# Squares of the layer-norm statistics in buffers of their own, ahead of the gelus; weight dequantizing placed between the prologue groups

## The edit

The statistics function is split. emit_sq queues a tile's squares on ScalarE, into eight buffers: six in a free part of v_sb's space, two in xq's. In the third block xq is needed by the epilogue, so the seventh and the eighth square share sqscr512, and the eighth stays in the function with the matmuls. emit_sq for the next tile is called before the gelus of the present one; the matmuls keep their place. Apart from that, the dequantizing of the first two weight matrices, which stood behind the prologue, is now before its groups 0 and 2.

```diff
+        self.sqF1 = A("sqF1", [128, 6, 512], BF16, alias="v_sb", sub=48128)
+        self.sqX = A("sqX", [128, 2, 512], BF16, alias="xq")
...
-    for g in range(NT // 4):
-        emit_prologue_group(p, M, [g * 4 + k for k in range(4)], io["x_src"], "ln",
-                            [(M.xq4f1, k, f"xf1{k}") for k in range(4)], h0_consume)
-    h_qt_ready = [("ve", p.c("ve"))] * NQ
+    h_qt_ready = [None] * NQ
...
-    w_big[0] = prep_big(0, None, list(range(NF)))
-    w_lora[0] = prep_lora(0, None)
-    w_big[1] = prep_big(1, None, list(range(NF)))
-    w_lora[1] = prep_lora(1, None)
+    for g in range(NT // 4):
+        if g == 0:
+            w_lora[0] = prep_lora(0, None)
+            w_big[0] = prep_big(0, None, list(range(NF)))
+        elif g == 2:
+            w_big[1] = prep_big(1, None, list(range(NF)))
+            w_lora[1] = prep_lora(1, None)
+        emit_prologue_group(p, M, [g * 4 + k for k in range(4)], io["x_src"],
+                            "ln", [(M.xq4f1, k, f"xf1{k}") for k in range(4)],
+                            h0_consume)
+    h_qt_ready = [("ve", p.c("ve"))] * NQ
...
-    def emit_stats(k):
+    sq_gate = [None] * NF
+
+    def _sqb(oc, s):
+        if oc < 6:
+            return M.sqF1[:, oc, :]
+        if s < 2:
+            return M.sqX[:, oc - 6, :]
+        return M.sqscr512[:]
+
+    def emit_sq(k, s):
+        slot = k % 3
+        cur_evs = y1q[k][0]
+        hi = NF if s < 2 else 7
+        vs = {}
+        for oc in range(hi):
+            qw = [("ae", cur_evs[oc])]
+            if oc == 6 and s == 2:
+                if p.sqscr_gate:
+                    qw.append(p.sqscr_gate)
+            elif sq_gate[oc]:
+                qw.append(sq_gate[oc])
+            vs[oc] = p.add("scalar", lambda e, oc=oc, slot=slot, s=s:
+                           e.activation(_sqb(oc, s), M.ySB[:, slot, oc, :],
+                                        AF.Square), waits=qw, inc="ae")
+        return vs
+
+    def emit_stats_mm(k, sqvs, s):
...
-            qw = [("ae", cur_evs[oc])]
-            if p.sqscr_gate:
-                qw.append(p.sqscr_gate)
-            sqv = p.add("scalar", lambda e, oc=oc, slot=slot: e.activation(
-                M.sqscr512[:], M.ySB[:, slot, oc, :], AF.Square), waits=qw,
-                inc="ae")
+            if oc in sqvs:
+                sqv = sqvs[oc]
+            else:
+                sqv = p.add("scalar", lambda e, slot=slot: e.activation(
+                    M.sqscr512[:], M.ySB[:, slot, 7, :], AF.Square),
+                    waits=[("ae", cur_evs[7]), ("mm", qmv)], inc="ae")
...
-            p.sqscr_gate = ("mm", qmv)
+            if oc >= 6 and s == 2:
+                p.sqscr_gate = ("mm", qmv)
+            else:
+                sq_gate[oc] = ("mm", qmv)
...
-        qmv = emit_stats(0)
+        if s == 2:
+            for xs in (0, 1):
+                p.xq_free[f"xf{xs}"] = p.add(
+                    "sync", _nop, waits=[sqx_last], inc=f"xf{xs}")
+        qmv = emit_stats_mm(0, emit_sq(0, s), s)
...
+            sqvs_next = emit_sq(qt + 1, s) if qt + 1 < NQ else None
             gelu_vs = []
...
-                qmv = emit_stats(qt + 1)
+                qmv = emit_stats_mm(qt + 1, sqvs_next, s)
...
+        sqx_last = ("mm", qmv)
```

More of the change, by code:

```diff
@@ L1185, in emit_stats @@
                 qw2.append(p.pf5_gate)
-            qmv = p.add("tensor", lambda e, oc=oc: e.matmul(
-                M.pf[5][:], M.ones128[:], M.sqscr512[:],
+            qmv = p.add("tensor", lambda e, oc=oc, slot=slot, s=s: e.matmul(
+                M.pf[5][:], M.ones128[:], _sqb(oc, s),
                 start=(oc == 0), stop=(oc == NF - 1), skip_group_check=True),
                 waits=qw2, inc="mm")
-            p.sqscr_gate = ("mm", qmv)
+            if oc >= 6 and s == 2:
+                p.sqscr_gate = ("mm", qmv)
+            else:
+                sq_gate[oc] = ("mm", qmv)
         return qmv
```

## The computation

```python
def _qlora_linear(x, q, scale, bias, la, lb):
    w = _dequant(q, scale)                       # (q / 7.5 - 1) * scale per group of 16
    base = einsum('btd,od->bto', x, w) + bias
    lora = einsum('btr,or->bto', einsum('btd,rd->btr', x, la), lb)
    return base + lora

h = x                                            # x is layer-normed before
for blk in range(3):
    y = _qlora_linear(h, ...2*blk)
    y = gelu(_layernorm(y, g, b))
    y = _qlora_linear(y, ...2*blk+1)
    h = y + h
```

## Where the time went without the edit

| | us |
|---|---|
| median of 3 runs | 8313.68 |
| lowest, highest of the 3 | 8171.49, 8323.65 |
| the profiled execution | 8172.51 |
| span of its slowest core, which the profile shows | 8171.0 |
| busy in it: PE, ACT, DVE, POOL | 4878.9, 3011.1, 2841.5, 568.1 |

### Profiler output for the unedited kernel

The page is one execution under the profiler, slowest core; times in us unless marked ns, Lnnn a source line. Parts: engine busy times, 40 slices in busy tenths (PEclk is TensorE's granted clock), DMA queues, the critical chain, the costliest instruction groups (busy, mean ns, idle before and its releaser), DMA issues.

```text
span 8171.0 us, 57160 instructions; the slowest of 8 cores (8132.9 to 8171.0 us)
## 1 busy us (share of the span) xinstructions
PE 4878.9 (60%) x18624; PEld 1731.7 (21%) x18624; DVE 2841.5 (35%) x4889; ACT 3011.1 (37%) x4569; POOL 568.1 (7%) x660
## 2 busy tenths in 40 slices
PE   3555666877884333355566687778416646646553
PEld 1221222222221111122122222222102212212121
DVE  4433333122114666443433222221432332332434
ACT  1212444564563212121244456456303333333332
POOL 0000100000000000000010000000011111110000
PEclk8776888988997666677688899889758777778776
DMA  2111111001001222201111100100141010010111
GB/s 73 33 49 53 52 42 40 24 26 36 21 25 58 72 71 90 79 31 49 53 49 42 40 24 26 38 22 23 68 118 29 18 40 27 18 40 27 42 41 59
DMA packets 120316, 362.17 MB, mean 44 GB/s; under 512 B 24464, under 2 KB 24464, under 8 KB 120016
## 3 DMA queue, kind: packets, MB, share of 16 engines
q1 hardware_dynamic: 120016, 358.51, 13.8%
HBM read 291.07 MB, written 67.37 MB: 44 GB/s over the span
## 4 chain that ended last, share of the span: by engine, by line
PE 51%; DVE 21%; DMA 12%; ACT 8%; POOL 4%; issue 3%; SPq 1%; DVEq 0%; POOLq 0%; ACTq 0%
PE pf L1146 9%; PE pf L785 8%; PE pf L825 8%; PE pf L814 7%; PE pf L629 3%; PE pf L878 3%; DMA xq<-xbuf 3%; ACT probs L795 3%; PE pf L719 3%; PE pf L648 3%; PE pb L475 2%; DMA xbuf<-xq 2%; POOL probs L803 2%; POOL apply_scr L1246 2%; DVE xq L565 2%
## 5 line engine op out<-in xcount | busy, mean ns | idle before, releaser
L795 ACT ACTIVATE probs<-pf,negM_col 128x512 bf16<-128x512 f32 x2304 | 1587.5, 689 | 810.4 <-PE pf L785 796.8
L814 PE MATMUL pf<-probs,v_sb 128*128 128x512 bf16 x2304 | 909.0, 395 | 449.6 <-ACT probs L795 254.7
L475 PE MATMUL pb<-ident_bf,prep_bf 128*128 128x128 bf16 x1536 | 198.5, 310 | 1245.0 <-DVE prep_bf L331 457.6
L836 DVE RECIPROCAL rcp_row<-pf 1x512 f32<-1x512 f32 x128 | 428.3, 3346 | 1400.7 <-PE pf L825 1396.8
L785 PE MATMUL pf<-qT,kT 128*128 128x512 bf16 x2304 | 900.1, 400 | 0.0
L825 PE MATMUL pf<-probs,ones_col 128*1 128x512 bf16 x2304 | 887.4, 385 | 0.0
L803 POOL TENSOR_SCALAR_AFFINE_SELECT probs<-probs 128x512 bf16<-128x512 bf16 x512 | 313.4, 612 | 5468.3 <-ACT probs L795 5468.3
L1158 ACT ACTIVATE ySB<-pf,bcol 128x512 bf16<-128x512 f32 x384 | 264.7, 689 | 876.4 <-PE pf L1150 875.5
L1146 PE MATMUL pf<-hT,wbuf 128*128 128x512 bf16 x1536 | 387.3, 398 | 127.7 <-DVE l_bf L1127 91.1
L534 ACT ACTIVATE sq<-pb 128x1024 bf16<-128x1024 bf16 x128 | 131.2, 1025 | 893.7 <-DVE cols L528 893.7
L475 PEld LDWEIGHTS pb<-ident_bf,prep_bf 128*128 128x128 bf16 x1536 | 147.9, 140 | 1301.5 <-DVE prep_bf L331 421.5
(11 more groups left out here) (128 smaller groups left out, 5601.4 us busy)
## 6 DMA issues: line engine op xcount, KB each, us to landing
xq<-xbuf SPq DMA_DIRECT2D x128, 512.0 KB, 3.3
xbuf<-xq SPq DMA_DIRECT2D x96, 512.0 KB, 2.6
xq<-x SPq DMA_DIRECT2D x64, 512.0 KB, 3.6
rcp_bc<-rowrt SPq DMA_DIRECT2D x128, 256.0 KB, 3.4
xq4f<-xbuf SPq DMA_DIRECT2D x64, 512.0 KB, 3.8
wstage<-wqkvT SPq DMA_DIRECT2D x48, 512.0 KB, 4.4
wstage_i<-qwT SPq DMA_DIRECT2D x48, 512.0 KB, 3.7
screp<-scT SPq DMA_DIRECT2D x384, 64.0 KB, 2.3
```

The costliest lines, as they stand in the source:

```text
L475: v = p.add("tensor", lambda e, j=j: e.transpose(M.pb[pslot][:, j, :], M.prep_bf[:, prep_slot, j * 128:(j + 1) * 128], M.ident_bf[:]), wai ...
L795: ev = p.add("scalar", lambda e, kc=kc, h=h, ps=ps: e.activation(M.probs[:, kc % 2, :], ps[:], AF.Exp, bias=M.negM_col[:, h:h + 1], scale= ...
L814: p.add("tensor", lambda e, h=h, kc=kc, pO=pO: e.matmul(pO[:], M.v_sb[:, kc, h * 128:(h + 1) * 128], M.probs[:, kc % 2, :], start=(kc == 0 ...
L836: rc = p.add("vector", lambda e, pR=pR: e.reciprocal(M.rcp_row[:], pR[0:1, :]), waits=rw, inc="ve")
```

## Forecast, written ahead of the run

One chain bounds the last stage's loop: reciprocal, eight gelus, eight squares, second matrix product. Gains of 149, 65 and 17 us (gross 231), less 8 and 32, net about 190 us from 8172.51 us: 7985 us, range 7915 to 8090 us.

## Measured

| | before | after |
|---|---|---|
| median of 10 runs, us | 8256.06 | 8062.59 |
| lowest, highest of the 10, us | 8171.49, 8355.48 | 7981.74, 8295.11 |
| profiled execution, slowest core, us | 8171.0 | 8097.1 |
| the same executions, core 5, us | 8168.4 | 7967.6 |

The account below looks back on a forecast made before the run.

Parts of the forecast that it names:

- The main term: Last stage, behind the last gelu: almost all 10.67 us leaves the path, 149 us in two blocks, 65 us in the third.
- One reading beside the sum: Old stretch between last gelu and next LoRA matmuls, 10.67 us: TensorE mostly waits while ScalarE works 8 x 0.63 us.
- The squares fit ahead of the gelus: Between reciprocal and first gelu ScalarE idles 6.1 us; squares need 5.0 us; 0.4 us delay allowed, 8 us over 21 tiles.
- The lower clock: Second product after TensorE's idle time: first group may take 3.37 instead of 1.83 us, costing 32 us over 21 tiles.
- The strongest way to the other side: Lower clock through all eight groups of each second product: 259 us eat the gain, about 8210 us; no separate chance given.
- The openings: Three opening statistics of the blocks: each loses 10.67 - 5.0 = 5.6 us, 17 us in all.
- Zero for the prologue: Prologue: 126 us of weight dequantizing only placed elsewhere on VectorE's in-order queue; counted zero, within 15 us.

## Review

### Why the prediction was right

**The measured outcome and its cause.** The kernel became faster, 0.9764 of the time before, because the eight squares of a tile's statistics no longer stand between the last gelu and the second product. In the kernel before, each square waited for TensorE to read the one before it out of the single buffer. That stretch fell from 10.64 to 0.48 us, 21 times, 213 us; 10.8 us come from the openings of the three blocks, where the first tile's squares stand alone, and about 30 us are given back. Forecast were 7985 us, 0.977 of 8172.51 us; the lowest run is 7981.74 us, 0.977 of the lowest before.

**The main term was right, in mechanism and size.** Forecast: 10.67 us per tile in the first two blocks, and 9.3 in the third, where the eighth square stays behind the gelus for 1.33 us. Measured: 0.07 us left in the first two blocks, 1.32 us in the third. Two runs show that the whole gain needs both the place and the buffers, and that either alone brings some 60% of it. With the buffers alone, squares still behind the gelus, 6.54 us of the stretch stayed, since TensorE takes 0.43 us for most of the 16 matmuls, at the lower clock; the last stage took about 1909 us, from its first product to the end. With the place alone and one buffer, the stretch was gone (0.07 us), but the gelus ended 4.3 us later, because each square still waited for TensorE; about 1924 us. Together they give 1835 to 1840 us, from 2024 to 2039 us. One reading beside the sum was off: in the old stretch TensorE did not mostly wait. It ran at the lower clock (0.50) and, in the tile read on core 5, was idle for only 0.30 us of each 1.33-us step.

**The squares fit ahead of the gelus, as forecast.** The prediction saw a gap of 6.1 us for 5.0 us of squares and allowed 0.4 us of delay for the table load behind them. The first gelu starts 0.62 us later in the first two blocks, and not later in the third, with seven squares there; VectorE and GpSimd, which feed the gelus, set the pace, and the last gelu ends only 0.16 us later on the mean. The matmuls that sum the squares were forecast to run while the gelus do; in the tile shown they are done by 6448.2 us, 0.9 us before the first gelu, so that TensorE idles through all eight gelus. The Trainium skill ("ScalarE activation tables: per-element evaluation and per-set limits", section "What a function is on this engine") says that two functions in different sets are one ACT_TABLE_LOAD of 1283 ns apart, and that functions in one set need no switch. The trace agrees: in the last stage the gelus of all 24 tiles have a load of 1.28 us ahead of them and 16 of the 24 square roots too, before and after the change, and the squares between them bring no further one.

**The lower clock was the right cost, sized a little high.** The prediction took one group of 3.37 instead of 1.83 us off per tile, 32 us. Per tile the LoRA matmuls lose 0.18 us and the second product 0.78 us: 20 us. The reason is that before the change TensorE met the LoRA matmuls mostly at the lower clock too (2.56 to 3.60 us for eight, 3.38 us on the mean, against 3.56 us after), as it had run the statistics at the lower clock, and was back at the upper level when the second product started. What the change moves is the point at which the clock returns: from the LoRA matmuls, or their end, into the start of the second product, whose first group then takes 3.59 instead of 1.90 us, and that in only some of the tiles. With TensorE kept at work during the gelus by 48 more matmuls per tile, the first five tiles of the first two blocks took 58.3 to 58.8 us where the clock stayed up, against 59.97 to 62.25 us. The strongest way to the other side, the lower clock through all eight groups, did not come: the second group is back at 1.83 us in the tile shown, and on core 5 no second product takes over 2.3 us more than the shortest.

**The openings were sized high.** Forecast 5.6 us each, measured 3.9, 3.1 and 3.8 us, 10.8 instead of 17 us. The prediction took 10.67 us there before the change and ScalarE's 5.0 us after it. Measured from the first square to the end of the last matmul that sums them, it is 10.2, 10.1 and 10.2 us before, because the clock is still at the upper level at first and the steps begin at 1.11 us and not 1.33 (first opening, core 5: 1.00 granted from 6186 to 6190 us, 0.50 from 6195 to 6199 us). After the change it is 6.3, 5.7 and 6.2 us: the squares step by 0.66 us, so eight take 5.3 us, and the last one's matmul follows. In the first opening TensorE's clock falls on the way, so that two matmuls take 0.86 us per square; in the third block the eighth square waits for the seventh one's matmul. That makes 12.3 us, of which 1.4 us are lost again in the tiles ahead of the openings. The Trainium skill ("TensorE: Matmul & The Clock Gate", section "Wait — 56ns, not 53.3ns?") gives 426.7 ns from start to start for 512 columns at 1.2 GHz and 215.7 ns at 2.4 GHz; the traces agree at the lower level (0.43 us), and have 0.23 us at the upper in the products (1.83 us for eight).

**Zero for the prologue was right, within the 15 us allowed.** The prediction held that dequantizing the first two weight matrices between the groups of the prologue, and not behind it, only places the work elsewhere on VectorE's in-order queue. The way from the attention layer's last store to the first product became 4.0 us longer (302.2 against 298.2 us). With the old order put back, all else as after, it was 297.3 us, and the lowest run 7978.54 us.

**The sum.** 213.4 us from the stretch, less 3.4 us for the later gelus, 20.2 us for the clock and 2.5 us in the rest of the tiles, make 187.3 us; 10.8 us of openings less 4.0 us of prologue bring it to 194 us. Forecast were 190 us: 17 + 214 less 8 and 32. That the totals agree within 4 us is in part luck: the costs of the clock and of the later gelus were sized some 16 us too high, and the openings, the prologue and the rest came out some 13 us worse than forecast. The main term, 213 against 214 us, owes nothing to that.

### What to carry to other kernels

When a small chain of two engines stands behind the last step of a longer one, look in the in-order queue for an idle stretch that is already there, and check three numbers: how long it is, how long the work is without its hand-overs, and when the work's inputs are ready. Here the whole gain, 8.9 us per tile, needed both buffers of their own and an earlier place: one buffer drags the hand-over along to the new place (5.5 us gained), and the old place keeps the matmuls on the path (5.7 us gained). Count against it what the freed engine does afterwards: 12.66 us of idle time on TensorE just ahead of its heavy product brought the lower clock into the start of that product.

### What the runs showed that was not expected

- The matmuls of the statistics can bring the clock back ahead of the second product. With the squares in their own buffers but in the old place, the 16 matmuls ran without a pause and the clock rose before the last of them (0.51 granted from 6618 to 6624 us, 1.00 from 6624 us); eight LoRA matmuls then took 1.84 us, where they took 2.56 to 3.60 us before and 3.61 us after the change. Against the kernel before that gave 1.5 us per tile.
- 48 matmuls added per tile, 10.5 us of work that nobody reads, made the kernel's last stage some 30 us shorter, nearly all of it in the first two blocks, although in one tile the clock still fell behind an idle time of 2.55 us, where in another it stayed up behind 2.60 us.
